# Positions and the mask of kept tokens, two tiles at a time or one

## The chip, the cores and the metric

The kernel runs on one Trainium2 chip, on 8 cores that do not talk to each other. Each core takes 256 of the 2048 user sequences and writes its own part of the scores. The metric is the device time in microseconds of the slowest core.

## What is computed

The reference is a recommender of the transformer kind with 2 layers. 2048 user sequences of 64 item numbers each come in. The embedding rows of the items (64 float32 values) are looked up, positions are added, and tokens that carry the mask item are set to zero:

```
mask = (input_ids != NUM_ITEMS).astype(jnp.float32)[..., None]
seq = item_emb[input_ids] + pos_emb[None]
seq = seq * mask
for i in range(NBLOCKS):                       # 2 layers
    x = _layernorm(seq, ln1_g[i], ln1_b[i])
    q = x
    x = _mha(q, seq, Wq[i], bq[i], Wk[i], bk[i], Wv[i], bv[i])   # one head, causal, masked keys and queries
    x = x + q
    x = _layernorm(x, ln2_g[i], ln2_b[i])
    res = x
    x = jax.nn.relu(x @ W1[i] + b1[i]) @ W2[i] + b2[i]
    x = x + res
    seq = x * mask
seq_emb = _layernorm(seq, lnf_g, lnf_b)[:, -1, :]
return seq_emb @ out_item_emb.T                # (2048, 64) x (64, 25000)
```

Each core therefore looks up 256 x 64 = 16384 rows and writes 256 x 25000 scores.

## The kernel before, in words

The 16384 tokens of a core are 128 tiles of 128 tokens, two user sequences to a tile. A tile is 64 float32 columns on 128 partitions. Eight tiles form what the code calls a sequence of tiles, SEQ(n, u): pass n of 4 and lane u of 4, 16 in all, held side by side in the SBUF tensor `tokens` for the whole first phase. In this document "sequence" means such a block of eight tiles.

GpSimd (POOL) makes them, in the function under `@block.gpsimd`, one instruction stream in the order of the tiles. `gather(i)` (L1080) issues one indirect DMA that brings the 128 embedding rows of tile i into `tokens`. `place(j)` works on PER tiles at once: it waits until their gathers have landed, adds the positions (L1088), waits for that addition, and multiplies by the mask of kept tokens (L1090), which counts up the semaphore `seq_made`. The loop issues the gather of tile i and then places what was gathered LAG = 4 tiles earlier. With PER = 2 a place comes behind every second gather. `gathered` is an array of semaphores, one for each place within a sequence and each parity of the sequence.

The other engines run a software pipeline of "halves" (`all_halves`). A half treats, in one fixed order written by hand, the first layer's first part for two lanes (`first`), its second part for the two lanes before (`second`), the token statistics of the next two (`zero`), and the second layer for last tokens only (`rows`, `done`, `end`). Every engine meets a new sequence through `sequence_made`, which waits until `seq_made` counts all its tiles. The first to do so is VectorE (DVE) in `token_stats` (L839), eight statistics instructions for each lane. TensorE (PE) turns the same tiles later (L429), ScalarE (ACT) reads what PE leaves (L748, L733, L705). Between the first halves PE and ACT turn the output embedding table (L296, L305). In the last stretch the scores are multiplied (L513), evicted by ACT and DVE (L524, L526) and stored by SP (L1067).

The constants that set the loop:

```
    SEQS = LANES * PASSES
    PER = 2
    LAG = 4
```

Of the kernel before, what the change touches and what calls it, by code (L numbers as in the profile page):

```python
# [33 lines left out]
def recommender(nc, ids, item_emb, pos_emb, wqT, wkT, wv, w1, w2, cols, rows, out_emb, const, out):  # L34
# [15 lines left out]
    SBUFS = 7  # L50
    PG = P // BATCH
    SEQS = LANES * PASSES
    PER = 2
    LAG = 4
    RAWS = 4
    EL = 4
# [6 lines left out]
    with ctx:  # L63
        def sem(name):
            return ctx.enter_context(nc.semaphore(name))
# [119 lines left out]
        const_set = sem("const_set")  # L185
        gathered = [[sem(f"gathered{h}_{i}") for i in range(TILES // PER)] for h in range(2)]
        ids_in_rows = sem("ids_in_rows")
# [235 lines left out]
        def sequence_made(engine, n, u):  # L423
            engine.wait_ge(seq_made, (n * LANES + u + 1) * (TILES // PER))
        def flat(tile, lo=0, hi=512):
            return tile.rearrange("p t f -> p (t f)")[:, lo:hi] if len(tile.shape) == 3 else tile[:, lo:hi]
# [632 lines left out]
        with nc.Block() as block:  # L1059
# [11 lines left out]
            def _(pool):  # L1071
# [4 lines left out]
                def gather(i):  # L1076
                    q, t = i // TILES, i % TILES
                    if t == 0:
# [3 lines left out]
                        in_offset=bass.IndirectOffsetOnAxis(ap=idx_all[:, i:i + 1], axis=0),  # L1082
                        bounds_check=last_item, oob_is_err=False).then_inc(gathered[q % 2][t // PER], 16)
                def place(j):
                    q, t = j * PER // TILES, j * PER % TILES
                    here = tokens[:, q, t:t + PER, :]
                    pool.wait_ge(gathered[q % 2][t // PER], (q // 2 + 1) * (16 * PER))
                    nc.gpsimd.tensor_tensor(here, here, pos[:].unsqueeze(1).broadcast_to([P, PER, D]), ALU.add).then_inc(pos_added, 1)  # L1088
                    pool.wait_ge(pos_added, j + 1)
                    nc.gpsimd.tensor_tensor(here, here, bc(kept_all[:, j * PER:(j + 1) * PER]), ALU.mult).then_inc(seq_made, 1)  # L1090
# [80 lines left out]
```

## Time and profile before

| what | value |
|---|---|
| median of 3 runs (lowest, highest) | 514.36 us (424.04, 545.77) |
| the profiled execution | 425.88 us |
| its span, slowest core (range of the 8 cores) | 424.1 us (414.8 to 424.1) |
| PE busy | 293.1 us, 69% |
| DVE busy | 258.9 us, 61% |
| POOL busy | 201.4 us, 47% |
| ACT busy | 166.2 us, 39% |
| HBM read, written | 12.42 MB, 25.60 MB |

The profile describes one execution on its slowest core. Busy time alone says little here, because POOL's 201.4 us lie in the first 245 us of the span, where it is busy 8 tenths of every slice, and the stores lie in the last 100 us. Which engine is waited for in each stretch tells more than the shares over the whole.

### The profile page before, as it was taken

Reading aid. Unit: us, or ns where it says so; the run is one execution under the profiler, and the core shown is the slowest. Engines: PE = TensorE matmul, PEld = TensorE weight load, DVE = VectorE, ACT = ScalarE, POOL = GpSimd, SP = SyncE. Lnnn points to the kernel's source line nnn. Section 1 sums busy time; section 2 is a strip of 40 time slices with the busy share of each in tenths; the row PEclk is TensorE's granted clock in tenths of the full one; section 3 lists DMA queues with packets and bytes.
Section 4 is the critical chain, followed back from the end, with each engine's and each line's share of the span. In section 5 each row is a group of like instructions: output and inputs, shape, how many; then the busy total and the mean of one; then the engine's idle time right before and its main releaser. Section 6 shows DMA issues by size and latency. Waiting matters only on the chain.

```text
span 424.1 us, 6265 instructions; the slowest of 8 cores (414.8 to 424.1 us)
## 1 busy us (share of the span) xinstructions
PE 293.1 (69%) x2154; PEld 191.1 (45%) x2174; DVE 258.9 (61%) x971; ACT 166.2 (39%) x296; POOL 201.4 (47%) x286
## 2 busy tenths in 40 slices
PE   0014491172879888898888879799747967999770
PEld 0013471062647656647656558476533422434220
DVE  8460611933698797489699796987975131335450
ACT  1003240150357365155255264372603814566440
POOL 4788888888888888888888700000000000000000
PEclk9998587575999899679989999999986966899995
DMA  5126103010012000000000000000000554389997
GB/s 149 22 78 236 54 6 104 4 57 5 8 52 56 15 5 6 5 6 6 4 6 7 3 2 2 1 2 2 1 2 0 225 210 195 134 325 345 348 354 284
DMA packets 16373, 35.25 MB, mean 83 GB/s; under 512 B 6448, under 2 KB 8225, under 8 KB 16214
## 3 DMA queue, kind: packets, MB, share of 16 engines
q1 hardware_dynamic: 10176, 26.32, 17.3%
q10 hardware_dynamic: 2070, 7.52, 5.3%
q0 software_dynamic: 4096, 1.03, 1.6%
q8 instruction: 17, 0.28, 0.3%
q14 instruction: 14, 0.11, 0.1%
HBM read 12.42 MB, written 25.60 MB: 90 GB/s over the span
## 4 chain that ended last, share of the span: by engine, by line
POOL 30%; PE 29%; DVE 23%; issue 8%; DMA 5%; SPq 2%; ACT 1%; another core or an unknown queue 0%; POOLq 0%; DVEq 0%
POOL s_tokens L1080 21%; POOL s_tokens L1088 5%; PE pl L513 5%; DMA out_scores<-s_outs 4%; POOL s_tokens L1090 4%; PE po L513 3%; PE pl L429 3%; PE pl L617 2%; SPq L1067 2%; PE pl L608 2%; PE pm L625 2%; PE pl L637 2%; DVE s_work L863 2%; DVE s_st_den L885 1%; DVE s_work L891 1%
## 5 line engine op out<-in xcount | busy, mean ns | idle before, releaser
L1080 POOL DMA_INDIRECT s_tokens<-in_item_emb,s_idx_all x128 | 133.8, 1045 | 33.9 <-issue 22.2
L429 PE MATMUL pl<-s_ident,s_work 128*128 128x128 f32 x192 | 31.1, 307 | 32.1 <-DVE s_work L891 20.5
L839 DVE BATCH_NORM_STATS2 s_bn<-s_tokens 128x6 f32<-128x64 f32 x128 | 17.4, 209 | 50.3 <-POOL s_tokens L1090 50.3
L513 PE MATMUL pl<-s_embT,s_hid 64*128 64x500 f32 x120 | 41.3, 655 | 2.6 <-ACT s_outs L524 2.6
L429 PEld LDWEIGHTS pl<-s_ident,s_work 128*128 128x128 f32 x192 | 23.7, 155 | 39.4 <-DVE s_work L891 21.7
L524 ACT ACTIVATE s_outs<-pl 128x500 f32<-128x500 f32 x43 | 25.7, 635 | 23.1 <-PE pl L513 11.0
L1088 POOL TENSOR_TENSOR s_tokens<-s_tokens,s_pos 128x128 f32<-128x128 f32 x64 | 33.1, 518 | 1.4
L1090 POOL TENSOR_TENSOR s_tokens<-s_tokens,s_kept_all 128x128 f32<-128x128 f32 x64 | 29.3, 457 | 5.0
L513 PE MATMUL po<-s_embT,s_hid 64*128 64x500 f32 x80 | 29.9, 691 | 2.0 <-ACT s_outs L524 2.0
L748 ACT ACTIVATE s_work<-pl,s_col 128x512 f32<-128x512 f32 x16 | 12.0, 776 | 41.7 <-PE pl L429 34.8
L296 PE MATMUL po<-s_ident,s_outs 128*128 128x128 f32 (+1 forms) x100 | 19.0, 350 | 10.6 <-DMA s_outs<-in_out_emb 8.1
L305 ACT ACTIVATE s_embT<-po 128x512 f32<-128x512 f32 (+1 forms) x25 | 14.2, 589 | 27.5 <-PE po L296 26.8
L513 PEld LDWEIGHTS pl<-s_embT,s_hid 64*128 64x128 f32 x120 | 13.9, 194 | 20.6 <-ACT s_outs L524 12.1
L524 ACT ACTIVATE s_outs<-po 128x500 f32<-128x500 f32 x32 | 18.6, 635 | 10.6 <-DMA out_scores<-s_outs 5.9
L674 PE MATMUL pl<-s_work,s_bd_w 128*128 128x512 f32 x32 | 19.6, 744 | 2.1 <-ACT s_work L748 2.1
L296 PEld LDWEIGHTS po<-s_ident,s_outs 128*128 128x128 f32 (+1 forms) x100 | 15.3, 184 | 12.7 <-issue 12.2
L705 ACT ACTIVATE s_BLK<-pl 64x512 f32<-64x512 f32 x32 | 18.9, 591 | 5.2 <-PE pl L429 4.4
L733 ACT ACTIVATE s_work<-pl,s_cbias 128x512 f32<-128x512 f32 x16 | 11.0, 687 | 24.9 <-PE pl L608 20.8
L844 DVE BATCH_NORM_STATS2 s_bn<-pl 128x6 f32<-128x64 f32 x128 | 19.0, 217 | 2.2 <-PE pl L429 2.0
L429 PE MATMUL pl<-s_ident,s_VG 128*128 128x128 f32 x64 | 10.3, 299 | 13.5 <-DVE s_VG L851 13.2
L637 PE MATMUL pl<-s_work 64*64 64x64 f32 x512 | 19.4, 227 | 0.0
L526 DVE COPY s_outs<-pl 128x500 f32<-128x500 f32 x17 | 11.6, 679 | 11.4 <-DMA out_scores<-s_outs 7.6
(218 smaller groups left out, 614.4 us busy)
## 6 DMA issues: line engine op xcount, KB each, us to landing
out_scores<-s_outs SPq DMA_DIRECT2D x50, 500.0 KB, 5.7
s_outs<-in_out_emb ACTq DMA_DIRECT2D x12, 512.0 KB
s_tokens<-in_item_emb,s_idx_all POOLq DMA_INDIRECT x128
s_S<-in_const ACTq DMA_DIRECT2D x1, 1025.0 KB, 8.0
s_work<-in_ids SPq DMA_DIRECT2D x16, 4.0 KB
s_last_i<-in_ids SPq DMA_DIRECT2D x8, 0.1 KB
s_outs<-in_out_emb ACTq DMA_DIRECT2D x1, 106.0 KB
s_S<-in_rows SPq DMA_DIRECT2D x1, 96.0 KB
```

The lines of the kernel that those rows point to most:

```text
L296: m = nc.tensor.transpose(po[r % 2][:, a * P:a * P + n], raw[load % RAWS][0:n, at:at + 2, :].rearrange("p a f -> p (a f)"), ident[0:n, 0:n])
L429: m = nc.tensor.transpose(bank[:, x * P:(x + 1) * P], flat(tile, x * P, (x + 1) * P), ident[:])
L513: nc.tensor.matmul(banks[b][:, 0:NSL], hid[at, c * P:(c + 1) * P], embT[at, j * NSL:(j + 1) * NSL], start=True, stop=True).then_inc(produc ...
L524: m = nc.scalar.activation(to, banks[b][:, 0:NSL], ACT.Copy)
L637: m = nc.tensor.matmul(pl[u][h, k * S:(k + 1) * S], G[v][h, k * S:(k + 1) * S], KT[u][h, k * S:(k + 1) * S], start=False, stop=(k == TILES ...
L674: nc.tensor.matmul(pl[u][:], bd["w1"][:], QT[u][:], start=True, stop=True).then_inc(pe_g[g2], 1)
L705: nc.scalar.activation(BLK[v][h, :, h], pl[u][h, :].rearrange("p (k i) -> p k i", i=S), ACT.Copy).then_inc(act_g[g2], 1)
L839: m = nc.vector.bn_stats(bn[:, u, 1, t, :], SEQ(n0, u)[:, t, :])
L844: m = nc.vector.bn_stats(bn[:, u, 0, t, :], pl[u][:, t * D:(t + 1) * D])
L1080: nc.gpsimd.indirect_dma_start(out=tokens[:, q, t, :], out_offset=None, in_=item_emb, in_offset=bass.IndirectOffsetOnAxis(ap=idx_all[:, i: ...
L1088: nc.gpsimd.tensor_tensor(here, here, pos[:].unsqueeze(1).broadcast_to([P, PER, D]), ALU.add).then_inc(pos_added, 1)
L1090: nc.gpsimd.tensor_tensor(here, here, bc(kept_all[:, j * PER:(j + 1) * PER]), ALU.mult).then_inc(seq_made, 1)
```

## The change

PER goes from 2 to 1. The place works on one tile instead of two, so there are 128 places instead of 64, each behind one gather. The semaphores of `gathered` become 16 instead of 8, each counted up by one gather and not by two, and the count on which a sequence is waited for goes from 4 to 8 for each sequence.

```
--- before.py
+++ after.py
@@ -50,7 +50,7 @@
     SBUFS = 7
     PG = P // BATCH
     SEQS = LANES * PASSES
-    PER = 2
+    PER = 1
     LAG = 4
     RAWS = 4
     EL = 4
```

Only POOL's list of instructions changes. It follows here at the start of the loop: `DMA s_tokens` is a gather, the first TENSOR_TENSOR is the addition of positions, the second the multiplication by the mask. Before:

```order
L1080 DMA s_tokens<-in_item_emb,s_idx_all 128x64 [waits filled]
L1080 DMA s_tokens<-in_item_emb,s_idx_all 128x64 x5
L1088 ISA
L1088 TENSOR_TENSOR s_tokens<-s_tokens,s_pos 128x128 [waits gathered0_0]
L1090 TENSOR_TENSOR s_tokens<-s_tokens,s_kept_all 128x128 [waits pos_added]
L1080 DMA s_tokens<-in_item_emb,s_idx_all 128x64 x2
L1088 TENSOR_TENSOR s_tokens<-s_tokens,s_pos 128x128 [waits gathered0_1]
L1090 TENSOR_TENSOR s_tokens<-s_tokens,s_kept_all 128x128 [waits pos_added]
```

After six gathers the first two tiles are placed, and from then on two gathers and one place of 128 columns follow each other. The same stretch with the change:

```order
L1080 DMA s_tokens<-in_item_emb,s_idx_all 128x64 [waits filled]
L1080 DMA s_tokens<-in_item_emb,s_idx_all 128x64 x4
L1088 ISA
L1088 TENSOR_TENSOR s_tokens<-s_tokens,s_pos 128x64 [waits gathered0_0]
L1090 TENSOR_TENSOR s_tokens<-s_tokens,s_kept_all 128x64 [waits pos_added]
L1080 DMA s_tokens<-in_item_emb,s_idx_all 128x64
L1088 TENSOR_TENSOR s_tokens<-s_tokens,s_pos 128x64 [waits gathered0_1]
L1090 TENSOR_TENSOR s_tokens<-s_tokens,s_kept_all 128x64 [waits pos_added]
L1080 DMA s_tokens<-in_item_emb,s_idx_all 128x64
L1088 TENSOR_TENSOR s_tokens<-s_tokens,s_pos 128x64 [waits gathered0_2]
L1090 TENSOR_TENSOR s_tokens<-s_tokens,s_kept_all 128x64 [waits pos_added]
```

The first place comes behind the fifth gather, and then one gather and one place of 64 columns follow each other. No two gathers stand side by side after the fifth. DVE's, PE's, ACT's and SP's lists are the same in both kernels.

## Rows read from the trace of the kernel before

**Rows 1.** Spans of the cores: core, span, mean granted TensorE clock.
```profile
core 6: 424.1 us, clock 0.876
```
**Rows 2.** The page's part 4, the chain that ended last, by engine and by line.
```profile
POOL 30%; PE 29%; DVE 23%; issue 8%; DMA 5%; SPq 2%; ACT 1%; another core or an unknown queue 0%; POOLq 0%; DVEq 0%
POOL s_tokens L1080 21%; POOL s_tokens L1088 5%; PE pl L513 5%; DMA out_scores<-s_outs 4%; POOL s_tokens L1090 4%; PE po L513 3%; PE pl L429 3%; PE pl L617 2%; SPq L1067 2%; PE pl L608 2%; PE pm L625 2%; PE pl L637 2%; DVE s_work L863 2%; DVE s_st_den L885 1%; DVE s_work L891 1%
```
**Rows 3.** DVE's waits: line, waited for, us in total, times, longest.
```profile
DVE s_bn L839 <- POOL s_tokens L1090: 50.3, 8, 12.7
```
**Rows 4.** DVE in order of time: start, duration, line [idle before, releaser].
```profile
101.60 1.11 DVE L839 BATCH_NORM_STATS2 s_bn<-s_tokens 128x6 f32<-128x64 f32 x8 [12.68 <-POOL s_tokens L1090]
...
130.78 1.11 DVE L839 BATCH_NORM_STATS2 s_bn<-s_tokens 128x6 f32<-128x64 f32 x8 [0.85 <-POOL s_tokens L1090]
...
160.28 1.11 DVE L839 BATCH_NORM_STATS2 s_bn<-s_tokens 128x6 f32<-128x64 f32 x8 [0.99 <-POOL s_tokens L1090]
```
**Rows 5.** The chain that ended last, in order of time: start, us, what.
```profile
159.84 0.41 POOL s_tokens L1090
```
**Rows 6.** POOL in order of time, 10 to 24 us.
```profile
10.65 1.32 POOL L1080 DMA_INDIRECT s_tokens<-in_item_emb,s_idx_all  x1 [4.74 <-DVE s_tokens L358]
12.27 1.12 POOL L1080 DMA_INDIRECT s_tokens<-in_item_emb,s_idx_all  x1 [0.30 <-issue]
...
18.73 0.45 POOL L1088 TENSOR_TENSOR s_tokens<-s_tokens,s_pos 128x128 f32<-128x128 f32 x1
...
19.80 1.04 POOL L1080 DMA_INDIRECT s_tokens<-in_item_emb,s_idx_all  x1
21.14 1.00 POOL L1080 DMA_INDIRECT s_tokens<-in_item_emb,s_idx_all  x1 [0.31 <-issue]
22.17 0.46 POOL L1088 TENSOR_TENSOR s_tokens<-s_tokens,s_pos 128x128 f32<-128x128 f32 x1
22.71 0.40 POOL L1090 TENSOR_TENSOR s_tokens<-s_tokens,s_kept_all 128x128 f32<-128x128 f32 x1
23.25 1.03 POOL L1080 DMA_INDIRECT s_tokens<-in_item_emb,s_idx_all  x1
```
**Rows 7.** The two lines' instructions: shortest/median/longest ns, first and last start us.
```profile
L1088 POOL TENSOR_TENSOR s_tokens<-s_tokens,s_pos x64: 447/467/956, 18.7 to 241.4; 128x128 f32<-128x128 f32 x64
L1090 POOL TENSOR_TENSOR s_tokens<-s_tokens,s_kept_all x64: 398/399/948, 19.3 to 242.0; 128x128 f32<-128x128 f32 x64
```
**Rows 8.** POOL's memsets on line L320, same columns as rows 7.
```profile
L320 POOL MEMSET s_BLK<- x2: 941/943/945, 2.3 to 3.2; 128x1024 f32 x2
...
L320 POOL MEMSET s_bdg<- x1: 89/89/89, 1.3 to 1.3; 128x2 f32 x1
...
L320 POOL MEMSET s_G2B<- x1: 194/194/194, 1.7 to 1.7; 128x128 f32 x1
```
**Rows 9.** Busy time, 10.6 to 160.3 us, of L1088 and of L1090: stretch, length, busy (count).
```profile
10.60:160.30 149.70, 20.36 (x40) 0.83 0.17 50
...
10.60:160.30 149.70, 17.69 (x40) 0.83 0.17 50
```
**Rows 10.** POOL and DVE in order of time near 155.6 us.
```profile
155.56 0.95 POOL L1090 TENSOR_TENSOR s_tokens<-s_tokens,s_kept_all 128x128 f32<-128x128 f32 x1
...
155.56 0.69 DVE L819 SCALAR_TENSOR_TENSOR s_work<-s_sz_sum,s_tokens 128x512 f32<-128x512 f32 x1
```
**Rows 11.** The page's part 5: busy us, mean ns, idle before.
```profile
L1088 POOL TENSOR_TENSOR s_tokens<-s_tokens,s_pos 128x128 f32<-128x128 f32 x64 | 33.1, 518 | 1.4
```
**Rows 12.** POOL and DVE in order of time where the last sequences are wanted.
```profile
188.01 0.74 POOL L1090 TENSOR_TENSOR s_tokens<-s_tokens,s_kept_all 128x128 f32<-128x128 f32 x1
...
195.75 2.11 DVE L839 BATCH_NORM_STATS2 s_bn<-s_tokens 128x6 f32<-128x64 f32 x16
...
241.97 0.40 POOL L1090 TENSOR_TENSOR s_tokens<-s_tokens,s_kept_all 128x128 f32<-128x128 f32 x1
...
253.79 2.12 DVE L839 BATCH_NORM_STATS2 s_bn<-s_tokens 128x6 f32<-128x64 f32 x16
```

More of the change, by code:

```diff
@@ L52, in recommender @@
     SEQS = LANES * PASSES
-    PER = 2
+    PER = 1
     LAG = 4
```

## The prediction

> **What bounds the kernel now.** I read the spans of the cores first. The slowest is core 6 with 424.1 us [rows 1], and every row below is from it. The profiled execution took 425.88 us, which is 1.8 us outside the span. Then the chain of waits: GpSimd (POOL) holds the largest part, 30%, and its three lines are exactly those that the change touches, L1080, L1088 and L1090 with 21%, 5% and 4% [rows 2]. The waits of VectorE (DVE) tell who is held up: the first operation on fresh tokens, L839, waits 50.3 us in 8 waits for L1090 [rows 3]. In order of time, the reader is to see that each of these waits ends with POOL: 12.68 us at 101.60, but only 0.85 us at 130.78 and 0.99 us at 160.28 [rows 4]. So POOL sets the pace up to 160.28, with DVE less than 1 us behind it at the last two of these points. There the chain leaves POOL: its last piece there is L1090 at 159.84 [rows 5], and L839 follows; from then on DVE, PE and ACT set the end. What the change does to POOL up to 160.3 us goes into the total; what it does later does not, as long as POOL stays ahead.
>
> What POOL has done by 160.28: a stage needs eight tiles of each sequence, and L839 waits there for the tenth sequence. That is tile 80 of 128, so 84 gathers (four run ahead) and 40 pairs.
>
> **The loop, taken apart.** One pair of tiles takes 3.45 us, from the gather at 19.80 to the one at 23.25 [rows 6]. Start to start: gather 1.34 (1.04 and a gap of 0.30), gather 1.03, add 0.54 (0.46 busy), multiply 0.54 (0.40 busy). Without the two elementwise operations that is 3.45 - 0.86 = 2.59 us.
>
> **What the change removes.** The 0.30 us gap between two gathers in a row goes, once for each pair. **What it adds:** one more add and one more multiply for each pair, with the small gaps around them. Per tile there is now gather 1.04 + 0.03, then 0.54 - 0.46 = 0.08 behind the add and 0.54 - 0.40 = 0.14 behind the multiply: 1.29 us without the operations, 2.58 for two tiles. The gap saved and the gaps added cancel (-0.01 us a pair, -0.4 us over 40 pairs; I put it at 0).
>
> **The price of an operation half as wide** decides. The medians are 467 ns for the add and 399 ns for the multiply at 128 columns [rows 7]; no row has 64. If an operation costs T = f + columns x rate, two of 64 columns cost T + f, so a pair of tiles grows by the two fixed parts. Bounds: f = 0, the halves cost half: no change. Or f = T, the width costs nothing: 0.87 us a pair, 34.6 us over 40 pairs. The nearest rows are POOL's own memsets, same engine and partitions: 89 ns for 2 columns, 194 for 128, 943 for 1024 [rows 8]. That is (943 - 89) / 1022 = 0.84 ns a column and 89 - 2 = 87, say 88 ns fixed. I take this: a pair grows by 2 x 0.088 = 0.176 us, **40 pairs by 7.0 us**. A memset reads nothing, so the true value is likelier above than below.
>
> **Blocked starts.** Up to 160.3 the 40 adds are busy 20.36 us and the 40 multiplies 17.69 us [rows 9]. 40 medians would be 18.68 and 15.96, so 1.68 + 1.73 = 3.4 us is excess. A long one shows where it comes from: the multiply of 155.56 takes 0.95 us while DVE is in its own wide SBUF work [rows 10]. Each instruction can be caught at its start, and twice as many start, so the excess can double: between 0 and 3.4 us more. I take **3.4 us**, since a start is what is caught in that row. The gathers keep their number.
>
> **The rest, at nothing.** The first place begins after five gathers instead of six, so tile 0 is asked for one gather step earlier, at 18.73 - 1.34 = 17.4, or 5.4 us after its gather's record ends (10.65 + 1.32 = 11.97) [rows 6]; before, tile 1 was asked for 5.3 us after its own (12.27 + 1.12 = 13.39 against 18.73). Idle time before all adds is 1.4 us [rows 11]; the transfers of gathered rows stay hidden behind four later gathers. If the rows landed later than that, every add would wait with the next gather queued behind it on POOL. DVE, PE, ACT and SP run the same instructions in the same order; only the counts on which they wait double. SP's and ACT's transfers are not moved.
>
> **After 160.** Sequence 11 (the twelfth) is ready at 188.01 + 0.74 = 188.75 and first wanted at 195.75, the last at 242.37 against 253.79 [rows 12]. POOL becomes the bound there only if a pair grows by over 7.0 / 8 = 0.88 us, or at the end by over 11.4 / 24 = 0.48 us. At 0.26 us it does not, so the shift at 160 is carried to the end whole. The stretch of output stores cannot take it up: it follows the last DVE and PE steps.
>
> **Sum**: 425.9 + 7.0 + 3.4 = **436.3 us**, +2.4%. Against the runs shown: 425.88 is 0.4% above the lowest, 424.04, and 88.5 us below the median, 514.36; the highest is 545.77. The one profiled execution has no place for 90 to 121 us more, and I cannot say from it whether the time told of the changed kernel contains them. If so, the same sum gives 514.4 + 10.4 = 524.8 and up to 545.8 + 10.4 = 556.2. What can be told from no change here is 2%, 8.5 us.
>
> **Rivals.**
>
> *Dearer fixed parts.* An add or multiply reads two operands where a memset reads none. The multiply with the same columns is 68 ns shorter than the add [rows 7], so something other than the width has a price of that size. With twice the memset's fixed part, 0.176 us each, a pair grows by 0.35 us: 14.1 + 3.4 = 17.5 us, **443.4 us**. The extreme, no shrinking at all, gives 34.6 + 3.4 us, and then POOL binds again at its last tile with (0.87 - 0.48) x 24 = 9.4 us more: 473 us. Against the extreme: memsets shrink with width by half and more.
> The Trainium skill (GPSIMD Engine Reference, section 3.1) gives 4497 ns for a two-input add of 2048 float32 columns, and per-instruction dispatch in two software hops. An estimate from that page: 2.2 ns a column, 281 ns for 128 columns, so 186 ns of the add and 118 ns of the multiply would be fixed, 0.30 us a pair, 12.2 us over 40 pairs and 441.5 us with the blocked starts. This rule speaks against the change; no row before has a second width of these operations to test it.
>
> *No change.* The fixed part is the memset's and blocked starts do not double: +7.0 us, 432.9 us. Or halves cost half: 426. For it: the gap saved is real, and the excess of 3.4 us may go with busy time, which hardly grows.
>
> *Faster.* One mechanism: a two-tile operand walks a repeated pattern (positions repeated over two tiles, the mask over each tile's 64 columns), a one-tile operand a plain row, and the plain row runs at the memset's rate: 89 + 62 x 0.84 = 141 ns for 64 columns. Then a pair needs 4 x 0.141 = 0.56 instead of 0.87 us, 0.31 less. DVE limits the gain: up to 101.60 POOL leads by far (24 pairs, 7.4 us), after that DVE's own pace gives only the two waits of 0.85 and 0.99 us [rows 4]: 9.3 us, **416.6 us**. It decides from a gain of (8.5 - 1.8) / 24 = 0.28 us a pair. Against it: it must nearly reach the price of an operation that reads nothing.
>
> *The change does not do what it says* is excluded: POOL's list shows single tiles throughout.
>
> **From the cases to the numbers.** Forecast 0.42, dearer fixed parts 0.20, no change 0.32, faster 0.06. The forecast lies 1.9 us above the line of 8.5 us, so some of it falls below and some of the no-change case above; I leave slower at 0.60, within 2% at 0.34, faster at 0.06. The likeliest's own range is 428 to 447 us. With a chance of 0.35, by the two high runs in three, the time told contains the 90 to 121 us. Leaving that out would leave out more than 2 in 10, so the range runs from 427 (below it: exact halves and faster) to 556 us.
>
> **What would show it.** Right: 128 adds and 128 multiplies with medians near 278 and 244 ns; one tile in 1.81 us (3.63 us for two); no gap of 0.30 between gathers behind the fifth; the tenth sequence ready near 170.7, with DVE's wait there larger than 0.99 us; the same distance from there to the end. The fixed part is wrong if the medians are elsewhere: each 10 ns in either moves the total by 0.8 us. Blocked starts are wrong if the excess over medians by that point is not near 6.8 us. What would make it wrong as a whole: a gap before or behind the gather that depends on the width, waits of adds for landed rows, or POOL still the bound at the last tile.

## The result

Working tile by tile makes the kernel slower. Ten interleaved runs of each give a ratio of 1.0405 to the kernel before, 95% interval 1.0345 to 1.0465, which is 17.2 us on a time of 424 us. The plain medians are 443.27 us (441.43 to 451.17) and 431.84 us (422.95 to 545.77); the comparison leaves out the executions in which the cores of one die ran late (by their times two of the three behind the first table's 514.36 us are such), and since some kernels below have hardly another kind, their times are read from cores 0 to 3, the die that kept its pace. There the median over all cores and executions is 438.6 us with the change (12 executions) and 417.8 us before (the 31 executions taken beside the experiments below).

The profiled execution took 440.85 us. The spans of the cores and, from the page, the chain that ended last, by engine and by line:

```profile
core 3: 439.0 us, clock 0.882
```
```profile
POOL 46%; PE 22%; DVE 12%; issue 8%; DMA 6%; SPq 2%; ACT 1%; POOLq 0%; DVEq 0%; ACTq 0%
```

POOL's part of the chain goes from 30% [rows 2] to 46%. DVE's wait for its product grows to 71.0 us in 9 waits, where there were 8 with 50.3 us [rows 3]. The page's groups with both of POOL's operations (busy, mean ns, idle before):

```profile
L839 DVE BATCH_NORM_STATS2 s_bn<-s_tokens 128x6 f32<-128x64 f32 x128 | 17.5, 209 | 71.0 <-POOL s_tokens L1090 71.0
...
L1090 POOL TENSOR_TENSOR s_tokens<-s_tokens,s_kept_all 128x64 f32<-128x64 f32 x128 | 42.8, 334 | 10.0
L1088 POOL TENSOR_TENSOR s_tokens<-s_tokens,s_pos 128x64 f32<-128x64 f32 x128 | 45.9, 358 | 3.4
```

The durations of both lines (shortest/median/longest ns), to be held against [rows 7]:

```profile
L1088 POOL TENSOR_TENSOR s_tokens<-s_tokens,s_pos x128: 312/331/1163, 17.9 to 268.2; 128x64 f32<-128x64 f32 x128
```
```profile
L1090 POOL TENSOR_TENSOR s_tokens<-s_tokens,s_kept_all x128: 292/293/833, 18.3 to 268.6; 128x64 f32<-128x64 f32 x128
```

Half the columns cost 331 instead of 467 ns and 293 instead of 399 ns. POOL in order of time, core 3, against [rows 6]:

```profile
18.73 1.03 POOL L1080 DMA_INDIRECT s_tokens<-in_item_emb,s_idx_all  x1
19.80 0.33 POOL L1088 TENSOR_TENSOR s_tokens<-s_tokens,s_pos 128x64 f32<-128x64 f32 x1
20.20 0.29 POOL L1090 TENSOR_TENSOR s_tokens<-s_tokens,s_kept_all 128x64 f32<-128x64 f32 x1
20.64 1.03 POOL L1080 DMA_INDIRECT s_tokens<-in_item_emb,s_idx_all  x1
```

One tile takes 20.64 - 18.73 = 1.91 us, two take 3.82. Before, two took 3.45 us on core 6 and 3.42 us on core 3, where the gap between two gathers is 0.27 us and not 0.30. Last, DVE's first operation on fresh tokens, which answers to [rows 4]:

```profile
111.72 1.11 DVE L839 BATCH_NORM_STATS2 s_bn<-s_tokens 128x6 f32<-128x64 f32 x8 [14.16 <-POOL s_tokens L1090]
...
144.51 1.11 DVE L839 BATCH_NORM_STATS2 s_bn<-s_tokens 128x6 f32<-128x64 f32 x8 [5.29 <-POOL s_tokens L1090]
...
176.57 1.11 DVE L839 BATCH_NORM_STATS2 s_bn<-s_tokens 128x6 f32<-128x64 f32 x8 [3.87 <-POOL s_tokens L1090]
```

The tenth sequence is ready at 176.57 us, 16.3 us later than the 160.28 of core 6; core by core it is 14.8 to 16.7 us later. The surprise comes behind it, at the fourteenth sequence. The same core, first before and then with the change:

```profile
221.07 2.12 DVE L839 BATCH_NORM_STATS2 s_bn<-s_tokens 128x6 f32<-128x64 f32 x16
```
```profile
242.19 1.11 DVE L839 BATCH_NORM_STATS2 s_bn<-s_tokens 128x6 f32<-128x64 f32 x8 [5.04 <-POOL s_tokens L1090]
```

Before, the statistics of the thirteenth and fourteenth sequence follow each other without a wait. With the change DVE waits for POOL once more, 5.04 us, and the chain runs through POOL up to that point. The wait is there on all eight cores, 2.99 to 5.04 us, and on none of them before.

### The profile page after: what moved, and what is told of

Its sections match the earlier page's. It is cut to its first block, busy times and chain, and to the rows that moved or that the text cites. A ratio compares the mean times of both kernels' runs of the same rounds, so it can differ in the third digit from the quotient of the medians.

```text
span 439.0 us, 6413 instructions; the slowest of 8 cores (437.7 to 439.0 us)
## 1 busy us (share of the span) xinstructions
PE 294.6 (67%) x2174; PEld 192.5 (44%) x2174; DVE 256.7 (58%) x971; ACT 166.7 (38%) x296; POOL 229.8 (52%) x414
## 4 chain that ended last, share of the span: by engine, by line
POOL 46%; PE 22%; DVE 12%; issue 8%; DMA 6%; SPq 2%; ACT 1%; POOLq 0%; DVEq 0%; ACTq 0%
POOL s_tokens L1080 28%; POOL s_tokens L1088 9%; POOL s_tokens L1090 8%; DMA out_scores<-s_outs 4%; PE pl L513 4%; PE pl L429 3%; PE po L513 3%; SPq L1067 2%; PE pl L608 2%; DMA s_fill_row<-in_item_emb 1%; PE pl L572 1%; PE pl L617 1%; PE pl L637 1%; PE pm L625 1%; PE pr L561 1%
## 5 line engine op out<-in xcount | busy, mean ns | idle before, releaser
L1080 POOL DMA_INDIRECT s_tokens<-in_item_emb,s_idx_all x128 | 136.1, 1063 | 25.0 <-DVE s_tokens L358 5.0
L429 PE MATMUL pl<-s_ident,s_work 128*128 128x128 f32 x192 | 29.6, 297 | 34.6 <-DVE s_work L891 23.6
L1090 POOL TENSOR_TENSOR s_tokens<-s_tokens,s_kept_all 128x64 f32<-128x64 f32 x128 | 42.8, 334 | 10.0
L1088 POOL TENSOR_TENSOR s_tokens<-s_tokens,s_pos 128x64 f32<-128x64 f32 x128 | 45.9, 358 | 3.4
L513 PE MATMUL pl<-s_embT,s_hid 64*128 64x500 f32 x120 | 39.9, 628 | 2.9 <-ACT s_outs L524 2.9
L429 PEld LDWEIGHTS pl<-s_ident,s_work 128*128 128x128 f32 x192 | 22.8, 151 | 40.6 <-DVE s_work L891 24.9
L524 ACT ACTIVATE s_outs<-pl 128x500 f32<-128x500 f32 x43 | 25.8, 637 | 21.3 <-DMA out_scores<-s_outs 9.6
L513 PE MATMUL po<-s_embT,s_hid 64*128 64x500 f32 x80 | 28.1, 648 | 1.8 <-ACT s_outs L524 1.7
L429 PE MATMUL pl<-s_ident,s_VG 128*128 128x128 f32 x64 | 12.2, 352 | 20.5 <-DVE s_VG L851 20.5
L608 PE MATMUL pl<-s_work,s_bd_m 128*128 128x512 f32 x32 | 21.7, 816 | 0.0
L637 PE MATMUL pl<-s_work 64*64 64x64 f32 x512 | 19.4, 228 | 0.0
L429 PEld LDWEIGHTS pl<-s_ident,s_VG 128*128 128x128 f32 x64 | 9.9, 182 | 21.7 <-DVE s_VG L851 21.5
```

Of the source, the lines that this page charges most:

```text
L429: m = nc.tensor.transpose(bank[:, x * P:(x + 1) * P], flat(tile, x * P, (x + 1) * P), ident[:])
L513: nc.tensor.matmul(banks[b][:, 0:NSL], hid[at, c * P:(c + 1) * P], embT[at, j * NSL:(j + 1) * NSL], start=True, stop=True).then_inc(produc ...
L524: m = nc.scalar.activation(to, banks[b][:, 0:NSL], ACT.Copy)
L608: nc.tensor.matmul(pl[u][:], bd["m"][:], QT[u][:], start=True, stop=True).then_inc(pe_g[g], 1)
L637: m = nc.tensor.matmul(pl[u][h, k * S:(k + 1) * S], G[v][h, k * S:(k + 1) * S], KT[u][h, k * S:(k + 1) * S], start=False, stop=(k == TILES ...
L1080: nc.gpsimd.indirect_dma_start(out=tokens[:, q, t, :], out_offset=None, in_=item_emb, in_offset=bass.IndirectOffsetOnAxis(ap=idx_all[:, i: ...
```

## The experiments

Three questions: does the loss come from a fixed part of each operation, whatever stands around it; does DVE's blocking of POOL share in it; and does a second point bind behind the tenth sequence? The last five kernels looked for the way to the other side.

### POOL's loop without the layers

The kernel keeps its setup and the making of tokens, with sequences placed by 1, 2, 4 and 8 tiles in turn, and leaves out all layers and scores.

```
+    SIZES = [1, 2, 4, 8] * 4
...
-                all_halves(half_act, act)
...
-                all_halves(half_pe, pe)
...
-                all_halves(half_dve, dve)
```

> Leaves out everything behind the making of the tokens (layers and scores; the stores write token values), so that VectorE is silent while GpSimd works; sequences 0, 4, 8, 12 are placed one tile at a time, the next by two, four and eight. Theory 'fixed part' (an elementwise operation costs a constant plus a rate by columns): adds of 64, 128, 256, 512 columns 331, 467, 739, 1283 ns and multiplies 293, 399, 612, 1036 ns, on one line each; a tile takes 1.91, 1.72, 1.65, 1.62 us. Rival 'alternation' (a short operation is dear because it stands between two gathers, or the pattern of two tiles is dear): the values leave the line at 256 and 512. Rival 'blocked starts': the excess over medians, 5.3 us up to tile 80 in the changed kernel, goes to under 0.5 us here, since nobody blocks; if it stays, it is not VectorE's.

The groups by shape (busy, mean ns, idle before):

```profile
L1089 POOL TENSOR_TENSOR s_tokens<-s_tokens,s_pos 128x64 f32<-128x64 f32 x32 | 10.5, 329 | 1.0
L1091 POOL TENSOR_TENSOR s_tokens<-s_tokens,s_kept_all 128x64 f32<-128x64 f32 x32 | 10.3, 322 | 2.5
L1089 POOL TENSOR_TENSOR s_tokens<-s_tokens,s_pos 128x128 f32<-128x128 f32 x16 | 7.4, 466 | 0.3
L1091 POOL TENSOR_TENSOR s_tokens<-s_tokens,s_kept_all 128x128 f32<-128x128 f32 x16 | 6.4, 399 | 1.3
L1089 POOL TENSOR_TENSOR s_tokens<-s_tokens,s_pos 128x256 f32<-128x256 f32 x8 | 5.9, 732 | 0.2
L1089 POOL TENSOR_TENSOR s_tokens<-s_tokens,s_pos 128x512 f32<-128x512 f32 x4 | 5.1, 1270 | 1.4 <-DMA s_tokens<-in_item_emb,s_idx_all 1.4
L1091 POOL TENSOR_TENSOR s_tokens<-s_tokens,s_kept_all 128x256 f32<-128x256 f32 x8 | 4.9, 613 | 0.6
L1091 POOL TENSOR_TENSOR s_tokens<-s_tokens,s_kept_all 128x512 f32<-128x512 f32 x4 | 4.2, 1042 | 0.3
```

Adds of 64 to 512 columns take 329, 466, 732 and 1270 ns, expected 331, 467, 739, 1283; multiplies from 128 columns on 399, 613 and 1042, expected 399, 612, 1036. All lie within about 1% of one line each: 2 x 331 - 467 = 195 ns plus 2.12 ns a column, and 2 x 293 - 399 = 187 ns plus 1.66 ns a column. A tile takes 1.91, 1.72, 1.63 and 1.59 us when placed by one, two, four and eight (core 0), where 1.91, 1.72, 1.65 and 1.62 were expected. The fixed part of an operation is thus shown without any of the rest of the kernel.

The 64-column multiplies have a mean of 322 only because a single one of 1167 ns falls while DVE still sets up; the 23 of them after 75 us have a mean of 292. So the excess over the medians goes away with the other engines' work. This run silences PE and ACT together with DVE; which of them it was can be read in the trace of the changed kernel (core 3, one multiply of POOL and what DVE did):

```profile
135.49 0.83 POOL L1090 TENSOR_TENSOR s_tokens<-s_tokens,s_kept_all 128x64 f32<-128x64 f32 x1
```
```profile
135.48 0.69 DVE L819 SCALAR_TENSOR_TENSOR s_work<-s_sz_sum,s_tokens 128x512 f32<-128x512 f32 x1
```

DVE's operation ends at 136.17 us, POOL's at 136.32. On this core 25 of POOL's 256 operations take over 450 ns. 24 of them overlap one of DVE's 512-column operations with both operands in SBUF (L819, L823, L858, L891) and end 0.14 to 0.18 us behind the end of one; the 25th overlaps a 2048-column one. Of the 231 shorter operations 31 overlap only wide DVE operations that read PSUM, and are not held. So it is DVE that holds them, by its operations with two operands in SBUF.

### The same number of operations, not between single gathers

```
+                    for a in range(PER):
+                        nc.gpsimd.tensor_tensor(here[:, a:a + 1, :], here[:, a:a + 1, :], pos[:].unsqueeze(1), ALU.add).then_inc(pos_added, 1)
...
+                    for a in range(PER):
+                        nc.gpsimd.tensor_tensor(here[:, a:a + 1, :], here[:, a:a + 1, :], bc(kept_all[:, j * PER + a:j * PER + a + 1]), ALU.mult).then_inc(seq_made, 1)
```

> Two tiles placed behind every second gather as before, but each add and each multiply issued as two of 64 columns in a row. Fixed part: a pair grows by 0.38 us as in the changed kernel, ratio to before 1.035 to 1.045, POOL binds at the tenth sequence some 15 us later. Alternation (the place between two gathers is what costs, not the number of operations): ratio 1.00 to 1.01.

The ratio is 1.0431 (1.0284 to 1.0578). POOL in order of time, one pair:

```profile
62.77 1.00 POOL L1080 DMA_INDIRECT s_tokens<-in_item_emb,s_idx_all  x1 [0.27 <-issue]
63.78 0.61 POOL L1089 TENSOR_TENSOR s_tokens<-s_tokens,s_pos 128x64 f32<-128x64 f32 x2
64.46 0.54 POOL L1092 TENSOR_TENSOR s_tokens<-s_tokens,s_kept_all 128x64 f32<-128x64 f32 x2
65.15 1.04 POOL L1080 DMA_INDIRECT s_tokens<-in_item_emb,s_idx_all  x1
```

It is the number of operations that costs, since the place is the same as before. But two in a row overlap a little: 0.61 and 0.54 us for two, not 0.66 and 0.59, and a pair takes 3.70 us (63.78 to 67.48 for the next add, core 7), 0.28 more than the 3.42 of that core before and not 0.38. The tenth sequence is ready at 172.49 us on core 0, 11.3 us later than before and not 15. So the first case of the expectation holds in sign, cause and ratio, and its 0.38 us a pair was too much. Cores 0 to 3 have a median of 434.9 us, against 438.6 with the change. These 17 us are more than the 11.3: at the fourteenth sequence DVE waits for POOL again, 5.0, 4.9 and 2.9 us on cores 0 to 2, and not on core 3.

### Only the add in two

The first loop of the edit above without the second.

> Two tiles placed as before, only the add issued as two of 64 columns, the multiply still 128 wide. Fixed part: 2 x 331 - 467 = 195 ns a pair, 7.8 us at the tenth sequence, no second wait there at the fourteenth, ratio 1.015 to 1.022. Alternation: ratio 1.00 to 1.01. If fixed parts overlap between two operations in a row, less than 1.015.

The ratio is 1.0177 (0.9994 to 1.036), an interval that by itself does not exclude no change. Cores 0 to 3 have 422.2 us, 4.4 more than before, and the trace shows why: the pair grows by 0.13 us, from 3.42 to 3.55 (between the gathers at 63.72 and 67.27 of core 1), half of what two more operations cost, and the tenth sequence is ready 4.6 to 5.9 us later on these cores. So the cost follows the number of operations, and here too two in a row save part of a fixed part: 0.13 us and not 0.195. This is the overlap that the expectation allowed for, if at a lower ratio.

### Where the second wait comes from

These two place one tile at a time in one part of the program only, `SIZES = [1] * 10 + [2] * 6` and `SIZES = [2] * 10 + [1] * 6`, in place of one value of PER.

> The first ten sequences (tiles 0 to 79) are placed one tile at a time, the last six by two. Theory 'two binding points' (the changed kernel loses some 15 us up to the tenth sequence and another 4.5 to 6 us at the fourteenth, where VectorE waits for GpSimd a second time): the tenth is ready at some 176 us, the fourteenth at 234, before VectorE wants it at 236 to 237; no wait there, ratio to before 1.024 to 1.034. Rival 'only the first 80 tiles count': as the changed kernel, 1.035 to 1.045.

> The first ten sequences are placed by two, the last six one tile at a time. Two binding points: the tenth sequence at 160 to 161 us as before, the fourteenth 65.6 us later at 226, where VectorE wants it at 221 to 225: a wait of 1 to 5 us, ratio 1.005 to 1.015. Rival 'only the first 80 tiles count' (the prediction's step): no wait at the fourteenth, ratio 1.00.

DVE in order of time on core 1, first with the first ten sequences tile by tile:

```profile
176.41 1.11 DVE L840 BATCH_NORM_STATS2 s_bn<-s_tokens 128x6 f32<-128x64 f32 x8 [3.38 <-POOL s_tokens L1091]
209.11 2.11 DVE L840 BATCH_NORM_STATS2 s_bn<-s_tokens 128x6 f32<-128x64 f32 x16
236.17 2.12 DVE L840 BATCH_NORM_STATS2 s_bn<-s_tokens 128x6 f32<-128x64 f32 x16
```

then with the last six tile by tile:

```profile
160.35 1.11 DVE L840 BATCH_NORM_STATS2 s_bn<-s_tokens 128x6 f32<-128x64 f32 x8 [2.15 <-POOL s_tokens L1091]
192.42 2.11 DVE L840 BATCH_NORM_STATS2 s_bn<-s_tokens 128x6 f32<-128x64 f32 x16
219.34 1.10 DVE L840 BATCH_NORM_STATS2 s_bn<-s_tokens 128x6 f32<-128x64 f32 x8
225.47 1.11 DVE L840 BATCH_NORM_STATS2 s_bn<-s_tokens 128x6 f32<-128x64 f32 x8 [5.03 <-POOL s_tokens L1091]
```

In the first kernel the statistics of the thirteenth and fourteenth sequence stand in one row of 16 without a wait. In the second they are torn apart by a wait of 5.03 us. Both hold on each of cores 0 to 3. There is no ratio for either, so the times of cores 0 to 3 decide: 433.6 us and 423.3 us, against 417.8 before. That is 15.8 us and 5.5 us; together 21.3 us, and the whole change costs 20.8 us there. The first, 1.038 times the time before, is above the expected 1.024 to 1.034 and would by its size alone also fit the rival; that it has no wait at the fourteenth sequence, and that the second kernel loses time without touching the first 80 tiles, decide against it. The two points are shown, and they add up.

### Fewer and wider operations

PER = 4 and PER = 8, a change of that one number each.

> Four tiles placed behind every fourth gather. Fixed part: 3 x 1.34 + 1.03 for gathers, 0.08 + 0.74 for the add, 0.14 + 0.61 for the multiply: 6.62 us for four tiles against 6.90, or 0.14 us a pair less. Up to 101.6 us that is 24 x 0.14 = 3.4 us; then VectorE's own pace adds at most the two waits of 0.85 and 0.99 us: 3.4 to 5.2 us faster, ratio 0.988 to 0.992. Rival 'readiness' (larger places deliver the last tiles later and VectorE waits longer): ratio 1.00 or above.

> Eight tiles, a whole sequence, placed at once behind every eighth gather. Fixed part: 7 x 1.34 + 1.03 for gathers, 0.08 + 1.27 for the add, 0.14 + 1.04 for the multiply: 12.9 us a sequence against 13.2 by four and 13.8 by two. The sixth sequence is ready some 5.2 us before 101.6; after it VectorE's own pace binds, so 5 to 7 us faster than before on cores not held up, ratio 0.980 to 0.990. Rival 'readiness': VectorE's operation waits for a wide add and multiply at the end of each sequence and the gain is gone, ratio 1.00 or above.

There is no ratio for either. On cores 0 to 3 the medians are 411.2 and 408.8 us, 6.6 and 9.0 us under 417.8: the sixth sequence is ready at 96.63 us by four and 94.39 us by eight, against 100.75 us before, all on core 1. The fixed part thus works in both directions, and the rival, late readiness, is out. Both gains are above the expected 3.4 to 5.2 and 5 to 7. On cores 1 and 3 DVE does not wait for the tenth sequence any more, and the wait that went there was 4.26 us on these cores and not the 0.99 of core 6 from which the expectations were worked out.

The chip as a whole did not gain: the fastest of six executions took 429.05 us with four and 437.78 us with eight, against 422.37 and 423.4 us for the kernel before beside them, because cores 4 to 7 did not follow. Why they did not stays open. As the slowest core counts, neither beats the kernel before.

### The multiplication taken off POOL

Four tiles at a time, and POOL only adds. DVE fills the tokens ahead so that the addition gives zero for a masked token.

```
+            done(nc.vector.tensor_tensor(fill_row[:], fill_row[:], pos[:], ALU.add))
...
-                nc.vector.tensor_copy(tokens[:, q], fill_row[:].unsqueeze(1).broadcast_to([P, TILES, D])).then_inc(filled, 1)
+                nc.vector.tensor_tensor(tokens[:, q], bc(kept_all[:, q * TILES:(q + 1) * TILES]), fill_row[:].unsqueeze(1).broadcast_to([P, TILES, D]), ALU.mult).then_inc(half_filled, 1)
+                dve.wait_ge(half_filled, q + 1)
+                nc.vector.tensor_tensor(tokens[:, q], tokens[:, q], pos[:].unsqueeze(1).broadcast_to([P, TILES, D]), ALU.subtract).then_inc(filled, 1)
...
-                    nc.gpsimd.tensor_tensor(here, here, bc(kept_all[:, j * PER:(j + 1) * PER]), ALU.mult).then_inc(seq_made, 1)
+                    nc.gpsimd.tensor_tensor(here, here, pos[:].unsqueeze(1).broadcast_to([P, PER, D]), ALU.add).then_inc(seq_made, 1)
```

> The multiplication by the mask leaves GpSimd: VectorE fills the tokens ahead of the gathers with mask x (row + position) - position instead of the row, so that GpSimd's addition, four tiles at a time, gives zero for a masked token. VectorE has 32 wide operations instead of 16 copies, 24 of them in stretches where it waited for tokens. GpSimd's loop takes 5.05 + 0.08 + 0.74 + 0.1 = 5.97 us for four tiles against 6.90. If GpSimd sets the pace up to the sixth sequence: that one is ready some 9 us before 101.6 us, ratio 0.970 to 0.985. Rival 'VectorE takes its place': its added work of some 15 us comes out in the time, ratio 0.99 or above.

Again there is no ratio. Cores 0 to 3 have a median of 406.6 us, 2.7% under 417.8, so in size as expected for them; the sixth sequence is ready at 89.74 us on core 1, 11 us earlier (4.1 of them come with four tiles at a time alone, as above), and DVE's added work does not show in the time. But the latest of cores 4 to 7 took 491.3 to 533.5 us in all six executions. With the whole chip in view the expectation failed, and the cause stays open.

### The mask as a value per partition

```
-                    nc.gpsimd.tensor_tensor(here, here, bc(kept_all[:, j * PER:(j + 1) * PER]), ALU.mult).then_inc(seq_made, 1)
+                    nc.gpsimd.tensor_scalar(here, here, kept_all[:, j:j + 1], None, ALU.mult).then_inc(seq_made, 1)
```

> The changed kernel (one tile at a time), the multiplication by the mask written with the mask as a value per partition instead of a second operand tensor, so that it reads one tensor. If the fixed part comes with the second operand (the prediction took a memset's 88 ns as the nearest price), the 64-column multiply falls from 293 ns to about the memset's 141: 12 us less by tile 80, ratio to before 1.00 to 1.015. If it comes with any operation that reads, it keeps 187 ns fixed and only the rate changes to the memset's 0.84 ns a column: about 240 ns, 4 us less by tile 80, ratio 1.025 to 1.035.

Both expectations fell. The ratio is 1.1123 (1.1007 to 1.1238):

```profile
L1090 POOL TENSOR_SCALAR s_tokens<-s_tokens,s_kept_all x128: 443/446/1538, 18.3 to 303.2; 128x64 f32<-128x64 f32 x128
```

The form that reads one tensor takes 446 ns at 64 columns where the form with two takes 293. What makes it dear was not tried; that it reads less does not make it cheap. It is also the fullest view of the mechanism: a tile takes 2.15 us, and DVE waits for POOL in 10 places for 100.6 us.

### Two gathers ahead instead of four

LAG = 2 in the kernel before.

> The kernel before, places two tiles behind the gather instead of four. Each sequence needs two gathers less ahead of its last place, 1.34 + 1.03 = 2.4 us, if the rows land in time (2.5 us from issue to landing in the changed kernel's page, and the first tile of a pair has two gathers behind it here, the second one). If they do: all of DVE's waits end 2.4 us earlier, ratio 0.993 to 0.996. If they do not, each place waits up to some tenths of a us with the gathers queued behind it, and the ratio is above 1.00; a tenth of a us a pair is 4 us by tile 80.

The ratio is 0.9954 (0.9916 to 0.9992), an interval just below 1 and no difference by the 2% line. It lies in the range of the first case, but not for its reason. The sixth sequence comes at 100.95 us on core 1 and 100.08 us on core 3, where it came at 100.75 and 100.93 before, and half a microsecond of the gain on core 3 is an earlier first gather. The add of positions now does wait for rows, by that time 2.2 us on core 1 and 2.6 us on core 3, which is what the two gathers less give. Over the whole loop it is 4.1 us in four waits on core 5, the slowest:

```profile
L1088 POOL TENSOR_TENSOR s_tokens<-s_tokens,s_pos 128x128 f32<-128x128 f32 x64 | 32.1, 502 | 5.7 <-DMA s_tokens<-in_item_emb,s_idx_all 4.1
```

What makes the 0.5% is not shown.

## Why the prediction was right or wrong

- **POOL sets the pace up to the tenth sequence; DVE less than 1 us behind.** Right in that the chain runs through POOL there: the time of the tenth sequence moved by 14.8 to 16.7 us. The less than 1 us was true of core 6, from which it was read, and of core 5; on the other six cores the same wait was 4.26 to 4.30 us before. For the same reason a longer wait at this point was no good sign to watch: on core 3 it went from 4.26 to 3.87 us, since DVE came later too.
- **The gap between gathers saved and the gaps added cancel.** Right within 2 us over the 40 pairs: 1.91 us a tile is 1.29 + 0.33 + 0.29, the sum as written.
- **The price of an operation half as wide: 88 ns fixed each, 7.0 us over 40 pairs.** This is the step that failed, a term mis-sized by more than a factor of two. The fixed parts are 195 and 187 ns, 0.382 us a pair, 15.3 us over 40. The memset was taken for the nearest row because of its engine and partitions; staying with it had its own warning beside it ("likelier above than below"). The rival of dearer fixed parts, 0.176 us each, had it nearly right. That its 443.4 us fall on the measured 443.27 is partly luck: its blocked starts were too high, and the second wait at the fourteenth sequence was missing from it.
- **The same price by the Trainium skill** (GPSIMD Engine Reference, section 3.1). From its 4497 ns for an add of 2048 columns the prediction had worked out an estimate of 2.2 ns a column with 186 and 118 ns fixed. The add agrees with the runs (2.12 ns, 195 ns). The multiply does not (1.66 ns, 187 ns), as one rate was used for both. The estimate's 441.5 us stood closer than my sum.
- **Blocked starts, 3.4 us more.** Too high. By the tenth sequence the adds are busy 28.76 us and the multiplies 26.46 us, for 80 medians of 26.48 and 23.44: an excess of 5.3 us, before 3.4, so 1.9 us more. The mechanism was right: the excess is POOL's operations held until a wide operation of DVE ends. Their number did not double with the number of operations: on core 6 the whole loop has 25 of them with the change (over 450 ns) and had 18 before (over 600 ns).
- **The tenth sequence at 170.7 us.** Measured 176.57 on core 3 and 175.86 on core 6. On core 6 in both kernels the shift is 15.6 us and the terms close: 15.3 from the fixed parts and 2.1 from the blocked starts, less 1.9 from gaps; the gathers take 88.3 and 88.4 us and begin at the same time.
- **After 160 the shift is carried whole, POOL binds only from 0.48 or 0.88 us a pair.** Failed too. I looked at the twelfth and the sixteenth sequence and left out the fourteenth. Core 6 before, the last multiply of that sequence and DVE's row in which it is wanted:

```profile
217.72 0.40 POOL L1090 TENSOR_TENSOR s_tokens<-s_tokens,s_kept_all 128x128 f32<-128x128 f32 x1
```
```profile
223.81 2.11 DVE L839 BATCH_NORM_STATS2 s_bn<-s_tokens 128x6 f32<-128x64 f32 x16
```

  It was placed at 218.12 us and wanted at the second half of the row, 223.81 + 1.06 = 224.87: 6.75 us over 16 pairs, 0.42 us a pair, the least margin of the three. With the change POOL needs 241.88 - 175.86 = 66.0 us from the tenth to the fourteenth sequence on this core, where it needed 218.12 - 160.28 = 57.8: 8.2 us more, which is over the margin. Core 0 of both kernels shows how the shift grows: 161.17 to 176.02 at the tenth sequence (14.9 us), 222.59 to 241.96 at the fourteenth (19.4 us), 417.7 to 437.7 at the end (20.0 us).
- **Rows landing late.** Right that they do not wait: idle before all 128 adds is 3.4 us, under 0.03 us each.
- **Forecast and rivals.** Slower was forecast, at +2.4%, and it came at +4.05%. Faster and no change were both excluded by the price. The likeliest's own range, 428 to 447 us, holds the measured 443.27, but by way of the terms above and not of the sum; the rest of the range, up to 556 us, was not needed, as none of the twelve executions with the change took over 451.17 us. The mechanism of the faster rival could have held for the add only, since the mask is broadcast over the 64 columns of a single tile too. The chance of 0.42 on the forecast against 0.20 on dearer fixed parts was the wrong way round, for a sum whose two unseen terms could mainly grow.

Between 20.8 us on cores 0 to 3 and 17.2 us on the slowest core lies another point. Before, the spans of the eight cores spread from 414.8 to 424.1 us; with the change they are 437.7 to 439.0. The second wait at POOL takes up what a core was late: DVE comes to the last two sequences between 248.96 and 254.93 us before, and between 270.95 and 273.14 us with the change. So the slowest core loses less than the median one.

## What to carry to other kernels

When an engine sets the pace with small operations, first find two widths of the same operation and take the fixed part from them. Another kind of operation on the same engine gave a wrong price in both directions here: the memset a fixed part of 88 ns where it was 195 and 187, the form with one operand tensor 446 ns at 64 columns where the form with two took 293. When a producer is slowed, compute its margin at every later place that waits for it, since the least margin need not be the first or the last. Read such a margin on several cores: here two cores had 1 us where six had over 4. And a producer's pace that binds all cores alike also hides how unequal they are.

## What the runs showed of the hardware

- An elementwise operation of POOL on 128 partitions in float32 is a constant plus a rate: the add 195 ns and 2.12 ns a column, the multiply by the broadcast mask 187 ns and 1.66 ns a column, from 64 to 512 columns. Two of 64 columns in a row take 0.04 to 0.06 us less than twice one.
- The multiply with a value per partition takes 446 ns at 64 columns; only this width was run.
- Two gathers in a row have a gap of 0.30 us between them on cores 0, 2, 4 and 6 of the kernel before and of 0.27 us on the others. It goes when an elementwise operation stands between them.
- Wide operations of DVE with both operands in SBUF hold POOL's adds and multiplies, which then end 0.14 to 0.18 us behind them; those that read one operand from PSUM do not.
